# Run sums of sorted graph edges: products with selection matrices replaced by a recurrence along each partition

## Chip, cores and metric

The kernel runs on one core of a Trainium2 chip. The metric is the device time of one execution in microseconds (us). A kernel's time is the median of several runs.

## The reference

Four graph layers run over 100,000 nodes with 64 features and 50,000 edges (`src`, `dst`, the second sorted). Each layer normalizes the node rows (layer norm, then relu) and adds its result to `x`. Cut to what matters, with `seg` for a sum over the edges that share a node:

```
L0:  3 times:  h = seg(h[dst] / deg(src), by src);      x += mean of the 4 states
L1:  m = mlp(h)[src] * mlp_e(edge_attr) * scale;        x += norm(h + seg(m, by dst) * res) * gamma + beta
L2:  3 times:  h = seg(w(src, dst) * h[src], by dst);   x += mean of the 4 states
L3:  as L2, once more with its own start
```

So the core of the work is, nine times over, a segment sum: rows are gathered by one end of the edges and added up over runs of equal keys of the other end; and once the same with an MLP's messages.

## The kernel before

Edges are padded to E = 392 x 128 = 50,176 positions and sorted on the chip: `keys`, `tables` (counts of each node) and `ranks` find each edge's place in the order by source (a = 0) and by destination (a = 1); records are scattered into that order (`s_rec`, `d_rec`). Then a position is a row: tile t holds positions 128 t to 128 t + 127, one to a partition, and a row's sum is only wanted where its run of equal keys ends. Tiles go in 56 groups of seven (G = 7).

The stages follow one another, each a block with a barrier at its end; SyncE clears semaphores as each begins. In order: `keys`, `tables`, `ranks`, `first_hop` (layer 0, rows read in order from `s_rec`; beside it GpSimd scatters `d_rec`), two calls of `hop` for a = 0 (second and third hop; the third scatters into `nodes` and normalizes all nodes beside it, `base`), `mlp_layer`, then for two layers `between` and three calls of `hop` for a = 1, and a last `between` that scatters the output. The six hops for a = 1 are here the fourth to the ninth. In the fourth to the seventh some of the dense node work runs beside the sums (`dense`: two chunks of 14 rows to a partition, four normalizations each in a turn of eight groups). The sixth and the ninth hop store no table.

In a hop, GpSimd gathers one tile per indirect transfer (line 1431, 392 of them, four buffers of seven tiles); a buffer is free when its group has been summed. SyncE loads each group's 896 keys to every partition (448 KB) and a row of joins. VectorE's `select` (line 903) compares these keys with the partition's own, which gives a 128 x 128 matrix of zeros and ones for each tile. TensorE multiplies it with the gathered rows (line 961). Runs that cross from one tile into the next are carried by a second product (line 964), whose right side is the last rows of the tile before, copied out of PSUM by ScalarE (`hand_on`, line 973), so each tile waits for the one ahead. VectorE's `post` scales the sums into the next table (line 1466) and adds them to `acc` (line 1469), each in two instructions, since even and odd tiles lie in two banks. The dense work's statistics, roots, shifts and applications (`Norm`, lines 270 to 303) go back and forth between VectorE and ScalarE, between these.

In `mlp_layer` VectorE's order in one slot is `first` (line 1774, statistics, staging of indices), `second`, `ln_in.shift`, `finish`, `third`, `messages`, `ln_out.shift`, for groups of different age; `finish` waits for `ln_out.done` of an older group and begins with line 1809. ScalarE's order is `first` (root, 14 applications, two copies, then line 1734 when TensorE's line 1686 is done) and then seven `hand_on`, between which the root and the applications of `ln_out` stand. SyncE issues loads in order, in `first_hop` the record loads among those that feed the scatter of `d_rec`, which wait for a buffer that the scatter frees.

## Time and profile before

| what | value |
|---|---|
| median of 3 runs | 9868.09 us (9851.77 to 9874.03) |
| span of the profiled execution, first to last instruction | 9866.4 us |
| busy: PE, PEld, DVE, ACT, POOL | 6853.8, 5064.3, 5369.2, 3627.8, 6830.6 us |
| DMA | 916.11 MB, mean 93 GB/s over the span |

The runs lie within 22 us of one another, and the profiled execution's span is 1.7 us below their median. PE is TensorE's products and PEld its weight loads, DVE is VectorE, ACT ScalarE, POOL GpSimd, SP SyncE. A q behind an engine's name means its sequencer or the transfers that it issues. Where an engine waits, the profile names what ended the wait.

### The profile page before, as it was taken

To read this page: it belongs to the slowest core of one execution; us is meant where nothing else is said; L and a number is where in the kernel's file an instruction comes from. 1 tells how busy PE (TensorE), PEld (TensorE's weight loads), DVE (VectorE), ACT (ScalarE), POOL (GpSimd) and SP (SyncE) were. 2 spreads that over 40 slices of the span, in tenths; PEclk is the share of its full clock that TensorE was granted. 3 is DMA by queue.
4 is the path that set the end of the run, shared out by engine and by line. 5 is a ranking of instruction groups with operands and counts; after the bars stand their busy time and mean duration, and the time that the engine had idled before them with its cause. 6 is when DMAs were issued, how large, how long until landed. Compare 5 with 4: busy or idle time off the path is not lost. (4 is left out here: it accounts for less than half of the span.)

```text
span 9866.4 us, 117645 instructions
## 1 busy us (share of the span) xinstructions
PE 6853.8 (69%) x25794; PEld 5064.3 (51%) x25794; DVE 5369.2 (54%) x21149; ACT 3627.8 (37%) x11422; POOL 6830.6 (69%) x6677
## 2 busy tenths in 40 slices
PE   7599786707879744438888248888892588999700
PEld 4355443405768633326666237677671476777600
DVE  9799898804422333336666567676667775221210
ACT  0011111104421233335555557677675674111100
POOL 7777777777747777777777047676771576777777
PEclk9899999955555555555555555555555555555555
DMA  6222211237654333333333344444445554432211
GB/s 143 56 57 48 56 21 34 69 51 139 143 91 106 102 97 99 96 84 96 94 97 96 85 115 128 119 129 122 110 112 126 138 130 107 105 92 76 67 40 39
DMA packets 1874471, 916.11 MB, mean 93 GB/s; under 512 B 1662956, under 2 KB 1700904, under 8 KB 1873860
## 3 DMA queue, kind: packets, MB, share of 16 engines
q1 hardware_dynamic: 795544, 499.16, 18.8%
q0 software_dynamic: 213248, 215.45, 10.2%
q10 hardware_dynamic: 865196, 196.73, 9.6%
q14 instruction: 384, 3.15, 0.1%
q8 instruction: 99, 1.62, 0.1%
HBM read 629.66 MB, written 286.87 MB: 93 GB/s over the span
## 5 line engine op out<-in xcount | busy, mean ns | idle before, releaser
L1431 POOL DMA_INDIRECT work<-table,end_idx x3136 | 3162.0, 1008 | 1817.9 <-issue 935.3
L961 PE MATMUL bank<-work 128*128 128x64 f32 x7056 | 2424.6, 448 | 1342.2 <-DMA work<-table,end_idx 1231.1
L964 PE MATMUL bank<-work 32*128 32x64 f32 x7820 | 2681.3, 444 | 233.0 <-ACT work L973 229.6
L961 PEld LDWEIGHTS bank<-work 128*128 128x128 f32 x7056 | 1767.1, 311 | 1768.5 <-issue 1375.5
L964 PEld LDWEIGHTS bank<-work 32*128 32x128 f32 x7820 | 1946.1, 307 | 703.5 <-ACT work L973 265.5
L303 ACT ACTIVATE work<-work 128x64 f32<-128x64 f32 x5488 | 2098.5, 432 | 467.9 <-DVE work L294 405.4
L973 ACT ACTIVATE work<-bank 32x64 f32<-32x64 f32 x3920 | 847.7, 216 | 2461.7 <-PE bank L964 2074.1
L270 DVE BATCH_NORM_STATS2 work<-work 128x6 f32<-128x64 f32 x5488 | 740.2, 211 | 804.3 <-ACT work L303 733.8
L1660 POOL DMA_INDIRECT acc<-nodes,work x784 | 805.0, 1027 | 277.3 <-issue 224.4
L642 POOL DMA_INDIRECT acc<-node_tab,acc x784 | 769.6, 982 | 259.3 <-issue 259.3
L903 DVE TENSOR_TENSOR work<-work,skey_col 128x896 f32<-128x896 f32 x504 | 547.8, 1087 | 137.8 <-ACT work L973 59.1
L667 ACT ACTIVATE work<-bank 128x392 f16<-128x392 f32 x392 | 173.5, 495 | 1188.6 <-PE bank L715 1138.4
L294 DVE SCALAR_TENSOR_TENSOR work<-work 128x14 f32<-128x14 f32 (+1 forms) x504 | 86.7, 172 | 956.2 <-ACT work L289 679.3
L1466 DVE TENSOR_TENSOR work<-bank,rdeg 128x256 f32<-128x256 f32 (+1 forms) x560 | 191.6, 384 | 755.5 <-DMA work<-table,end_idx 365.7
L1469 DVE TENSOR_TENSOR acc<-acc,bank 128x256 f32 (+3 forms) x896 | 302.0, 378 | 419.7 <-DMA work<-table,end_idx 284.6
L733 PE MATMUL bank<-work 128*128 128x392 f16 x1552 | 517.1, 333 | 0.0
L734 PE MATMUL bank<-work 128*128 128x392 f16 x1552 | 516.1, 333 | 0.0
L1153 POOL DMA_INDIRECT d_rec<-work,d_put x392 | 413.2, 1054 | 138.5 <-issue 119.2
L715 PE MATMUL bank<-acc 128*128 128x392 f16 x1568 | 308.9, 342 | 287.1 <-DVE work L788 287.1
L1958 POOL DMA_INDIRECT nodes_out<-work x392 | 400.0, 1020 | 141.0 <-issue 119.1
L1420 POOL DMA_INDIRECT nodes<-work,scat_idx x392 | 414.5, 1057 | 119.4 <-issue 115.1
L650 POOL DMA_INDIRECT s_rec<-work,acc x392 | 397.0, 1013 | 134.3 <-issue 120.0
(167 smaller groups left out, 8212.0 us busy)
## 6 DMA issues: line engine op xcount, KB each, us to landing
work<-skey SPq DMA_DIRECT2D x560, 448.0 KB
table<-work ACTq DMA_DIRECT2D x336, 224.0 KB, 3.3
work<-table,end_idx POOLq DMA_INDIRECT x3136
work<-xd SPq DMA_DIRECT2D x84, 448.0 KB
nodes<-zeros ACTq DMA_DIRECT2D x8, 3136.0 KB, 35.7
work<-lowrow SPq DMA_DIRECT2D x196, 128.0 KB, 3.0
work<-in_x SPq DMA_DIRECT2D x56, 448.0 KB, 3.7
nodes<-work ACTq DMA_DIRECT2D x56, 448.0 KB, 3.4
```

Of the source, the lines that this page charges most:

```text
L270: ins = nc.vector.bn_stats(self.bs[:, j, :], rows[:, j, :])
L303: ins = nc.scalar.activation(to[:, j, :], rows[:, j, :], func, scale=self.r[:, j:j + 1], bias=self.b[:, j:j + 1])
L642: nc.gpsimd.indirect_dma_start(looked[:, a, t, :], None, node_tab, bass.IndirectOffsetOnAxis(ap=node_idx[:, a, t:t + 1], axis=0)).then_inc ...
L733: nc.tensor.matmul(x_[:, 0:NHI], w, big[b % 2][:, h, :], start=False, stop=False)
L734: ins = nc.tensor.matmul(x_[:, 0:NHI], w, rest[b % 2][:, h, :], start=False, stop=h == 1)
L903: nc.vector.tensor_tensor(sel, kr, bcast(skey_col[:, a, bass.ds(g * G, G)], P), ALU.is_equal).then_inc(s_sel, 1)
L961: ins = nc.tensor.matmul(o, sel[:, k, :], rows[:, k, :], start=True, stop=not before)
L964: ins = nc.tensor.matmul(o, self.join[b % 2][:, k, :], self.inn[(b + k + 1) % 2], start=False, stop=True)
L973: nc.scalar.activation(self.inn[(b + k + 1) % 2], o[self.TOP:P, :], ACT.Copy).then_inc(self.s_in, 1)
L1420: nc.gpsimd.indirect_dma_start(to_nodes, bass.IndirectOffsetOnAxis(ap=scat_idx[:, a, t:t + 1], axis=0), tb[g % 2][:, k, :], None, bounds_c ...
L1431: nc.gpsimd.indirect_dma_start(got[b][:, k, :], None, source, bass.IndirectOffsetOnAxis(ap=idx[:, t:t + 1], axis=0)).then_inc(got_in[b].se ...
L1660: nc.gpsimd.indirect_dma_start(pair[b][:, r * G + k, :], None, nodes, bass.IndirectOffsetOnAxis(ap=gidx[b % 4][:, r, k:k + 1], axis=0)).th ...
```

## The change

A sorted position now belongs to partition position // 392 and tile position % 392, so that runs go along a partition's tiles. The records, the table and `xd` are read and written by partition, as contiguous pieces (`by_partition`). `Sums`, `select`, `load_keys`, the joins and `Order` are gone. In their place, VectorE runs two recurrences over the tiles, both held in PSUM (`Scan.group`): the running sum of the present run (multiplied by `same_run`, 0 where a key differs from the one ahead), and the sum of all rows with the partition's first key (`first_run`). `Runs` finds these flags group by group as records arrive, a run's length so far with a small scan, and from it 1/degree. Runs that cross from one partition to the next get their sums in one extra tile of 128 rows (`FIX`), from one product of TensorE with the matrix `follows` at the stage's end (`Scan.keep`, `carry`, `crossed`); that tile has its own normalization, table rows, scatter and place in `xd`. `Places` finds, once for each order, at which positions a node's sum is complete. `tables` computes for each node where its sum will stand, which `assemble` did for each edge. Table stores of the hops move from ScalarE's queue to SyncE's; VectorE's loops are written out. `post` needs one instruction where it had two.

The core of the diff:

```diff
+            def group(self, dve, g, fields, at):
+                a, c, cols = self.a, self.c, slice(g * G, g * G + G)
+                keys = kc[:, a, g * G + 1:g * G + G + 1]
+                c.do(nc.vector.tensor_copy(end_idx[:, a, cols], fields[:, :, at]))
+                c.do(nc.vector.tensor_copy(keys, fields[:, :, 0]))
+                c.wait()
+                c.do(nc.vector.tensor_tensor(same_run[:, a, cols], keys, kc[:, a, g * G:g * G + G], ALU.is_equal))
+                c.do(nc.vector.tensor_scalar(first_run[:, a, cols], keys, kc[:, a, 1:2], None, ALU.is_equal))
+                if g == 0:
+                    nc.vector.tensor_scalar(self.diag, ident[:], kc[:, a, 1:2], None, ALU.mult).then_inc(self.s_firsts, 1)
+                c.wait()
+                c.do(nc.vector.tensor_tensor_scan(self.count[:, cols], same_run[:, a, cols], ones[:, 0:G],
+                                                  self.count[:, g * G - 1:g * G] if g else 0.0, ALU.mult, ALU.add))
+                c.wait()
+                c.do(nc.vector.reciprocal(rdeg[:, a, cols], self.count[:, cols]))
...
+        class Scan:
...
+            def at(self, t):
+                return self.banks[t // G % len(self.banks)][:, t % G * C:(t % G + 1) * C]
+            def rows(self, g):
+                return self.banks[g % len(self.banks)][:, 0:GC].rearrange("p (k d) -> p k d", k=G)
+            def group(self, dve, g, rows):
                 for k in range(G):
-                    t, o = g * G + k, self.out(b, k)
-                    before = reused(i, b, 1) or k > 0
-                    if before and k == 0 and len(self.pairs) == 1:
-                        wait_apart(pe, ph.sem("passed_pe"), (self.s_in, t))
-                    ins = nc.tensor.matmul(o, sel[:, k, :], rows[:, k, :], start=True, stop=not before)
-                    if before:
-                        pe.wait_ge(self.s_in, t)
-                        ins = nc.tensor.matmul(o, self.join[b % 2][:, k, :], self.inn[(b + k + 1) % 2], start=False,
-                                               stop=True)
-                    ins.then_inc(self.s_tile, 1)
-            def hand_on(self, act, i, b, g, k):
-                if reused(i, b, 1) or k:
-                    act.wait_ge(self.s_tile, g * G + k)
-                    o = self.out(b, k - 1) if k else self.out(b - 1, G - 1)
-                    nc.scalar.activation(self.inn[(b + k + 1) % 2], o[self.TOP:P, :], ACT.Copy).then_inc(self.s_in, 1)
-            def summed(self, n):
-                return self.s_in, n * G
+                    t = g * G + k
+                    if t:
+                        dve.wait_ge(self.s_sum, 2 * t - 1)
+                    nc.vector.scalar_tensor_tensor(self.at(t), self.at(t - 1), same_run[:, self.a, t:t + 1], rows[:, k, :],
+                                                   ALU.mult, ALU.add).then_inc(self.s_sum, 1)
+                    if t:
+                        dve.wait_ge(self.s_sum, 2 * t)
+                    nc.vector.scalar_tensor_tensor(self.first, rows[:, k, :], first_run[:, self.a, t:t + 1], self.first,
+                                                   ALU.mult, ALU.add).then_inc(self.s_sum, 1)
+            def summed(self, groups):
+                return self.s_sum, groups * 2 * G
+            def keep(self, dve):
+                dve.wait_ge(*self.summed(NG))
+                nc.vector.tensor_copy(self.tail, self.at(T - 1))
+                nc.vector.tensor_copy(self.head, self.first).then_inc(self.s_kept, 1)
+            def carry(self, pe):
+                pe.wait_ge(self.s_kept, 1)
+                nc.tensor.matmul(self.carried, follows[:, self.a, :], self.tail, start=True, stop=True
+                                 ).then_inc(self.s_carry, 1)
+            def crossed(self, dve, to, sem):
+                dve.wait_ge(self.s_carry, 1)
+                nc.vector.tensor_tensor(to, self.carried, self.head, ALU.add).then_inc(sem, 1)
...
-        def select(a, g, kr, sel, s_sel):
-            nc.vector.tensor_tensor(sel, kr, bcast(skey_col[:, a, bass.ds(g * G, G)], P), ALU.is_equal
-                                    ).then_inc(s_sel, 1)
-        def load_keys(sp, a, g, keys_all, sem):
-            sp.dma_start(keys_all.rearrange("p k e -> p (k e)"),
-                         skey[a].unsqueeze(0)[:, bass.ds(g * (G * P), G * P)].to_broadcast([P, G * P])
-                         ).then_inc(sem, 16)
...
+                    rows(0)
+                    rows(1)
+                    for g in range(RD):
+                        d_record(g)
+                    rows(2)
+                    for g in range(RD, 2 * RD):
+                        d_record(g)
+                    for g in range(NG):
+                        if g + 3 < NG:
+                            rows(g + 3)
                         if g + 2 * RD < NG:
                             d_record(g + 2 * RD)
-                    for g in range(2 * RD):
-                        d_record(g)
-                    rows(0)
-                    rows(1)
-                    order.landed(sp)
-                    groups(sp, load)
...
+                    def arrive(g):
                         dve.wait_ge(s_rec_in[g % NB], g // NB * 16 + 16)
                         ln.stats(Chain(dve, s_dve, g * Norm.STEPS), got[g % NB], g)
+                        runs.group(dve, g, rec[g % NB], 2)
                         ln.shift(dve, g)
-                    statistics(0)
+                    scan.begin(dve)
+                    runs.begin(dve)
+                    arrive(0)
                     for g in range(NG):
-                        dve.wait_ge(s_kr[g % 2], g // 2 * 16 + 16)
-                        if g >= 2:
-                            dve.wait_ge(*sums.summed(g - 1))
-                        select(0, g, kr[g % 2], sel[g % 2], s_sel)
                         if g + 1 < NG:
-                            statistics(g + 1)
+                            arrive(g + 1)
+                        else:
+                            runs.link(dve)
                         if g:
                             post(g - 1)
+                        if g == NG - 1:
+                            runs.degrees(dve)
+                        runs.c.wait()
+                        if g == 0:
+                            runs.keep_firsts(dve)
+                        if g >= NB:
+                            dve.wait_ge(s_tab, g - (NB - 1))
+                            dve.wait_ge(s_acc, g - (NB - 1))
+                        ln.done(dve, g)
+                        scan.group(dve, g, got[g % NB])
+                    scan.keep(dve)
                     post(NG - 1)
-                    dve.wait_ge(s_acc, 2 * NG)
-        def hop(a, source, idx, to_table=None, to_nodes=None, dense=None, ordered=None, base=False):
+                    scan.crossed(dve, acc_fix[:], s_fix)
+                    dve.wait_ge(s_fix, 1)
+                    nc.vector.tensor_scalar(tb_fix, acc_fix[:], rdeg[:, 0, T:T + 1], None, ALU.mult).then_inc(s_fix, 1)
+                    dve.wait_ge(s_acc, NG)
...
+                    scan.begin(dve)
+                    if places:
+                        place.find(dve)
+                    for g in range(NG):
+                        i, b = divmod(g, TURN)
+                        if base and g:
+                            base_sum(g - 1)
                         if dense is not None:
-                            assert all(c.n == 5 + 4 * Norm.STEPS for c in nd)
-                    sums.start(dve)
-                    if order is not None:
-                        dve_turns(dve, turn)
-                    else:
-                        turns(dve, NT, turn)
-                    if dense is not None:
-                        nln[1].shift(dve, NT * 4 - 1)
-                    post(NT - 1, TURN - 1, NG - 1)
+                            stage_of_chunk(i, b % 2, b // 2)
...
+                    def stage(g):
+                        dve.wait_ge(s_rec[g % 4], g // 4 * 16 + 16)
+                        for r in range(2):
+                            ins = nc.vector.tensor_copy(gidx[g % 4][:, r, :], rec[g % 4][:, :, 1 - r])
+                        ins.then_inc(s_stage, 1)
+                        runs.group(dve, g, rec[g % 4], 2)
...
+                    def sums(i, b, g):
+                        runs.c.wait()
+                        dve.wait_ge(s_msg, g + 1)
+                        if g >= 2:
+                            dve.wait_ge(s_o, g - 1)
+                        scan.group(dve, g, msg[b % 2])
...
                             messages(i, b - 1, g - 1)
                         if age(i, b, 2):
                             ln_out.shift(dve, g - 2)
-                    sums.start(dve)
+                        if age(i, b, 1):
+                            sums(i, b - 1, g - 1)
...
```

In `hop` VectorE's order for group g is now: `base_sum` of the group ahead, `stage_of_chunk` of the dense work, `base_stats`, `post` of group g - 1, the shifts, the wait for the gathered rows, `scan.group` of g; at the end `scan.keep`, `post`, `fix` (the crossing tile) and `finish_chunk`. SyncE's order is the table store of g - 1, then dense loads and stores. ScalarE has only the roots, applications and stores of the dense and base work.

## Rows read from the trace of the kernel before

**Rows 1.** Windows by stage: us, busy us of PE, PEld, DVE, ACT, POOL, clock, DMA.

```profile
2180.00:2811.60 631.60, 487.70 (x1570) 391.67 (x1570) 249.21 (x1135) 269.22 (x841) 413.22 (x392) 0.50 0.69 129
2811.60:3341.20 529.60, 484.20 (x1570) 391.59 (x1570) 136.90 (x299) 84.68 (x392) 382.12 (x392) 0.50 0.48 100
4382.00:5524.20 1142.20, 936.32 (x2966) 686.30 (x2966) 687.87 (x2750) 645.67 (x1904) 804.96 (x784) 0.50 0.34 91
5771.90:6346.30 574.40, 485.83 (x1566) 390.91 (x1566) 390.52 (x1598) 392.07 (x1232) 404.80 (x392) 0.50 0.48 124
6346.30:6914.90 568.60, 485.83 (x1566) 390.88 (x1566) 390.07 (x1598) 392.06 (x1232) 403.96 (x392) 0.50 0.49 125
6914.90:7470.90 556.00, 485.54 (x1566) 390.95 (x1566) 355.50 (x1486) 392.05 (x1232) 415.68 (x392) 0.50 0.39 105
7723.30:8293.80 570.50, 485.86 (x1566) 390.90 (x1566) 389.94 (x1598) 392.08 (x1232) 405.75 (x392) 0.50 0.49 125
8293.80:8806.50 512.70, 485.06 (x1566) 391.00 (x1566) 129.72 (x282) 84.68 (x392) 377.83 (x392) 0.50 0.39 101
8806.50:9331.90 525.40, 485.38 (x1566) 390.96 (x1566) 96.81 (x170) 84.70 (x393) 392.77 (x392) 0.50 0.27 74
```

**Rows 2.** The page, part 1: busy time, share of the span, instructions.

```profile
PE 6853.8 (69%) x25794; PEld 5064.3 (51%) x25794; DVE 5369.2 (54%) x21149; ACT 3627.8 (37%) x11422; POOL 6830.6 (69%) x6677
```

**Rows 3.** Timeline of the fourth hop: start us, us, engine, line; idle before it.

```profile
5773.76 0.94 POOL L1431 DMA_INDIRECT work<-table,end_idx  x1 [0.30 <-issue]
...
6003.73 0.69 DVE L1466 TENSOR_TENSOR work<-bank,rdeg 128x256 f32<-128x256 f32 x2
...
6018.04 1.09 DVE L903 TENSOR_TENSOR work<-work,skey_col 128x896 f32<-128x896 f32 x1 [4.22 <-ACT work L973]
...
6018.37 1.58 POOL L1431 DMA_INDIRECT work<-table,end_idx  x1 [0.30 <-issue]
```

**Rows 4.** Timeline where stages meet: the bracket is the idle time before.

```profile
428.06 0.17 DVE L873 MEMSET work<- 64x128 f32 x1 [50.62 <-PEq L437]
...
2812.36 0.98 POOL L1431 DMA_INDIRECT work<-table,end_idx  x1 [89.31 <-POOLq L1113]
...
6346.93 0.94 POOL L1431 DMA_INDIRECT work<-table,end_idx  x1 [38.88 <-POOLq L1314]
...
8807.13 0.94 POOL L1431 DMA_INDIRECT work<-table,end_idx  x1 [15.67 <-POOLq L1314]
```

**Rows 5.** Timeline of VectorE, one group of the MLP stage.

```profile
4908.73 0.17 DVE L294 SCALAR_TENSOR_TENSOR work<-work 128x7 f32<-128x7 f32 x1 [6.13 <-ACT work L289]
...
4911.14 1.87 DVE L270 BATCH_NORM_STATS2 work<-acc 128x6 f32<-128x64 f32 x14
...
4913.24 0.18 DVE L276 TENSOR_TENSOR work<-work 128x14 f32<-128x14 f32 x1
...
4913.45 0.23 DVE L278 SCALAR_TENSOR_TENSOR work<-work 128x14 f32<-128x14 f32 x1
...
4915.37 0.17 DVE L294 SCALAR_TENSOR_TENSOR work<-work 128x14 f32<-128x14 f32 x1
...
4915.45 0.62 DVE L1809 TENSOR_TENSOR work<-work,gamma_b 128x448 f32<-128x448 f32 x1
...
4927.76 0.17 DVE L294 SCALAR_TENSOR_TENSOR work<-work 128x7 f32<-128x7 f32 x1 [6.38 <-ACT work L289]
```

**Rows 6.** Groups by line and shape, whole span: busy us, mean ns of one.

```profile
L903 DVE TENSOR_TENSOR work<-work,skey_col 128x896 f32<-128x896 f32 x504 | 547.8, 1087 | 137.8 <-ACT work L973 59.1 <-DMA work<-skey 43.2 <-issue 22.4
...
L1801 DVE SCALAR_TENSOR_TENSOR work<-bank,res_col,acc 128x256 f32<-128x256 f32 x56 | 27.1, 484 | 3.0 <-DMA xd<-work 2.2
...
L1801 DVE SCALAR_TENSOR_TENSOR work<-bank,res_col,acc 128x192 f32<-128x192 f32 x56 | 22.9, 410 | 0.0
```

**Rows 7.** Timeline of ScalarE in the same group of the MLP stage.

```profile
4924.81 1.16 ACT L1734 ACTIVATE work<-bank,work 128x448 f32<-128x448 f32 x2 [3.44 <-PE bank L1686]
...
4927.52 0.21 ACT L289 ACTIVATE work<-work 128x7 f32<-128x7 f32 x1
```

More of the change, by code:

```diff
@@ L423, in tables @@
             tab = take(NC, 4)
+            last, part, off = take(2, NC), take(2, NC), take(2, NC)
             XR = 4
@@ L1096, in first_hop @@
             got = [r[:, :, RW:DW] for r in rec]
-            kr = [take(G, P) for _ in range(2)]
-            sel = [take(G, P) for _ in range(2)]
             tb = [take(G, C) for _ in range(2)]
-            sums = Sums("h", 0, [(2 * b, 2 * b + 1) for b in range(NB)])
+            tb_fix = take(C)
+            runs = Runs(0, take(T), bank[5], bank[4])
+            scan = Scan("h", 0, bank[0:NB], bank[7][:, 0:C], bank[6][:, 0:C])
             ln = Norm("h", G)
-            tail = cursor[0]
             drec = [take(G, DW) for _ in range(RD)]
-            order = Order(0)
-            sview = s_rec.rearrange("(g k p) f -> g p k f", k=G, p=P)
+            sview = by_partition(s_rec)
             fview = fe_nat.rearrange("(g k p) d -> g p k d", k=G, p=P)
-            view = table[0][0:E, :].rearrange("(g k p) d -> g p k d", k=G, p=P)
-            def groups(eng, body):
-                for g in range(NG):
-                    body(0, g, g)
+            view = by_partition(table[0][0:E, :])
             with nc.Block() as block:
@@ L1186, in _ @@
                 @block.tensor
                 def _(pe):
-                    order.turn(pe)
-                    def sum_group(i, b, g):
-                        pe.wait_ge(s_sel, g + 1)
-                        if g >= NB:
-                            pe.wait_ge(s_acc, g * 2 - 2 * (NB - 1))
-                        ln.done(pe, g)
-                        sums.add_up(pe, i, b, g, sel[b % 2], got[b % NB])
-                    groups(pe, sum_group)
+                    runs.firsts(pe)
+                    runs.crossing(pe)
@@ L1246, in hop @@
             got = [take(G, C) for _ in range(NB)]
-            kr = [take(G, P) for _ in range(2)]
-            sel = [take(G, P) for _ in range(2)]
             tb = [take(G, C) for _ in range(2)]
-            sums = Sums("h", a, [(2 * b, 2 * b + 1) for b in range(NB)])
+            sum_fix, tb_fix = take(C), take(C)
+            scan = Scan("h", a, bank[0:NB], bank[7][:, 0:C], bank[6][:, 0:C])
+            place = Places(a) if places else None
             if base:
@@ L1563, in _ @@
+                    scan.keep(dve)
+                    post(NG - 1)
+                    fix()
                     if base:
[L1564 to L1566 removed]
+                        base_sum(NG - 1)
                     if dense is not None:
@@ L1607, in mlp_layer, with slots @@
             h = [room(2 * TURN + k, C) for k in range(4)]
-            sel = [room(2 * TURN + 4 + k, P) for k in range(4)]
-            sums = Sums("m", 1, [(5, 6)])
-            ln_in, ln_out = Norm("mi", 2 * G), Norm("mo", G)
+            runs = Runs(1, take(T), bank[5], bank[4])
+            scan = Scan("m", 1, bank[5:7], bank[7][:, 0:C], bank[4][:, C:2 * C])
+            ln_in, ln_out, ln_fix = Norm("mi", 2 * G), Norm("mo", G), Norm("mf", 1)
             xt = bank[4]
             gb, bb = (t[:].unsqueeze(1).to_broadcast([P, G, C]) for t in (gamma_b, beta_b))
-            fview = d_rec.rearrange("(g k p) f -> g p k f", k=G, p=P)
-            oview = xd.rearrange("(g k p) f -> g p k f", k=G, p=P)
-            def slots(eng, body):
+            rview = by_partition(d_rec)
+            oview = by_partition(xd[0:E, :])
+            def slots(eng, body, unrolled=False):
                 def turn(i):
@@ L1620, in turn @@
                         body(i, b, i * TURN + b)
-                turns(eng, NT, turn)
+                if unrolled:
+                    for i in range(NT):
+                        turn(i)
+                else:
+                    turns(eng, NT, turn)
                 for b in range(3):
```

806 lines of the change are left out of this document (376 added, 430 removed).

## Prediction

> **What bounds the kernel now.** I read the stages first: the windows cut where SyncE clears semaphores, which opens every stage. In each `hop` GpSimd is busy 378 to 416 us with 392 gathers [rows 1], and the page counts POOL and PE alike at 69% of the span [rows 2], so the question in each stage is which of the two ends last. The timeline answers for GpSimd: a gather takes 0.94 us and 0.30 us until the next is issued [rows 3], so 392 of them need 392 x 0.944 = 370 us busy and 119 of issue, 489 us, even if nothing disturbs them; in the ninth hop they are busy for 393, 23 us over the 370. The reader should see why: a gather that starts while VectorE runs the 896-wide compare of `select` (two inputs in SBUF) takes 1.58 us instead of 0.94 [rows 3]. The products of `Sums` follow with about 485 us of PE in each hop [rows 1], just under that, so there they cost mostly a tail: GpSimd stands idle 38.9 us at the end of the fourth hop, which has a dense part, and 15.7 at the end of the eighth, which has none [rows 4].
>
> Two stages differ. In the first hop GpSimd is done 89.3 us before the next stage [rows 4]: there the chain of products (PE 488 us in a 632 us stage [rows 1]) ends last. In the MLP stage it is a loop of latencies: VectorE's 7-wide `shift` comes at 4908.73 and 4927.76 [rows 5], a period of 19.03 us, and 56 x 19.03 = 1066 of the stage's 1142 us.
>
> **The scan's price.** No row shows VectorE writing PSUM or this recurrence, and it is the term on which all hangs: two `scalar_tensor_tensor` of 64 columns for each of 392 tiles, in ten stages. The nearest rows are L1801, the same instruction from PSUM with a pointer scalar and an SBUF tensor: 484 ns for 256 columns, 410 for 192 [rows 6], 1.16 ns a column; for 64 columns that is 262 ns, and I take 277, a little of the slope going to the fixed part. Behind an instruction on which it does not depend, the next one starts before that one's end, even where it carries a wait that is already met: L294 takes 0.17 us, and L1809 starts 0.08 us after L294's start [rows 5]. Behind one on which it does depend it starts 0.03 us after the end (L276 at 4913.24 for 0.18, L278 at 4913.45). In `Scan.group` each instruction depends on the one two back, so a pair costs 2 x (0.277 - 0.083) = 0.39 us: 2.72 us for a group of seven tiles, 152 us a hop. Bounds: 0.27 us, if both go at the pitch of `bn_stats` (14 in 1.87 us, 0.134 each [rows 5]); 0.62 us, if nothing overlaps, 2 x (0.277 + 0.035). I stay at 0.39 because L1801 is nearest in kind.
>
> **Part by part.**
>
> *Dense hops*, the fourth to the seventh (574, 569, 556 and 571 us [rows 1]). GpSimd: the excess over 370 is 35 us in the fourth. The two-input work that can cause it is 56 `select` of 1.09 us [rows 6], 61 us, and 84 dense operations of the same width (six per turn and chunk, 7 turns, 2 chunks), 92 us; so `select` owns 61/153 of it, 14 us, and its removal leaves 21. The scan has one tensor in SBUF and one in PSUM, as L1466 has, beside which no gather here grew; I charge it nothing, and if it were as bad as `select` it would be 20 us a hop. GpSimd then ends at 370 + 21 + 119 = 510 us (517 in the sixth, whose busy time is 416). VectorE: 391 us busy [rows 1], minus `select` 61, minus the four half-width operations 56 x 1.36 = 76 (0.69 for L1466's two [rows 3], as much for L1469's), plus two whole-width ones 56 x 1.1 = 62, plus 26 for the gaps of 0.035 us in the chains and for extra waits, plus the scan 152: 494 us, under 510. GpSimd stays the bound with 3% to spare; from a pitch of (510 - 342)/392 = 0.43 us on it is VectorE. Tail, estimated from these durations: landing 3.5 us, one group's scan 2.7, `post` 1.1, the crossing tile 1, two `finish_chunk` 2.2, the store 4 and the stage's end, in all 16; and 5 for VectorE's in-order waits on gathers. 531, 531, 538 and 531 against 2270: -140 us.
>
> *Hops without a dense part.* The excess is 8 us in the eighth and 23 in the ninth; only `select` is there to cause it, and it goes. Of their tails the last group's chain, 7 x 1.24 (485/392), gives way to a scan group and one more store: 4 and 5 us. -12 and -28. The second hop: excess 12; its 529.6 - 382 - 119 = 28 us of waits and tail against 16 in the eighth, 12 more, and 4 of tail; `Places` puts some ten 392-wide operations in front (+3, VectorE has room): -25. The third hop issues 784 indirect transfers before and after; `select` out, the crossing tile's scatter in: -7.
>
> *First hop.* GpSimd's 392 scatters last 413 + 119 = 532 us; `select`, again the only long two-input operation, owns about 35 of the 43 us excess, so 497. But the record loads sit behind `d_record` in SyncE's queue, which waits for scatters: the load of group 45 cannot be issued before scatter group 48 has landed. The scatters begin 632 - 532 - 89 = 11 us into the stage, so that is at 11 + 49/56 x 497 = 446 us; eleven groups follow at VectorE's pace of 7 us (statistics 2.0, `Runs.group` 1.05, `post` 1.0, scan 2.72, estimated from the durations above), then 12 us of landing and tail: 535 us against 632. -95, and at best, with GpSimd alone as the bound, -115.
>
> *MLP.* Here it matters what is queued behind the scan: `sums` stands between `ln_out.shift` and the next `first`, inside the loop, while VectorE idles 6.4 us ahead of that `shift` [rows 5]. From the 7-wide `shift` to the 14-wide one is 6.64 us; `select` leaves 1.0 (issued behind a `shift`), the scan adds 2.72 and `Runs.group` 1.05 (seven small operations, 0.1 each or 0.2 where dependent): 9.4. From there to the next 7-wide `shift` is 12.39 us; ScalarE's root at 4927.52 no longer waits behind two `hand_on` after 4924.81 + 1.16 [rows 7]: 10.9. Together 20.3 against 19.03: 56 x 1.27 = +71, and the crossing tile's normalization at the end +5: +76 us. GpSimd (17.5 us for 14 gathers, and stalls) only waits longer.
>
> *The rest.* The index arithmetic added to `tables`, some 20 us of VectorE, fits into the 50.6 us for which it idles there at the end [rows 4]; uncovered it would be +20, and it may stall a few gathers (+4). `assemble` is shorter (-4). The stages between layers alternate VectorE and ScalarE in the same order: 0. The crossing tile's last scatter: +2.
>
> Sum: -140 - 12 - 28 - 25 - 7 - 95 + 76 + 2 = -229 us. The profiled span is 9866.4 us, so 9637; the median of the runs, 9868.1, is 1.7 above the span: **9639 us**, 2.3% less.
>
> **Rivals.**
>
> *Nothing overlaps in the scan (slower).* At 0.62 us a pair a group costs 4.4 us. MLP: 56 x 1.65 = +92. Dense hops: VectorE 342 + 245 = 587 against 510, 77 x 3.5 (the sixth has no table store) = +270. First hop, eleven groups: +18. 9639 + 380 = 10020 us. It decides from a pitch of about 0.53 us on, where the sum is 9850. Against it stands the early start of L1809.
>
> The Trainium skill has a rule for it: "VectorE: DVE Perf Modes", section The DRAIN you can't avoid, lets the next operation start only when the pipe is empty; by it the pair would be 0.55 us or more and the sum 9890 us or more. The trace does not agree where operations have nothing unfinished to wait for (14 `bn_stats` in 1.87 us); for a chain through PSUM no row shows it.
>
> *PSUM output costs something, overlap holds.* A pair near 0.50: MLP +43, dense hops (342 + 196 - 510) x 3.5 = +98, first hop +8: 9788 us. No row speaks for or against it.
>
> *The MLP does not lengthen.* The product that ScalarE awaits in the loop (3.44 us [rows 7]) runs at a granted clock of 0.50, that is 1.2 GHz [rows 1]. With TensorE relieved of the sums the clock may be granted otherwise; at 2.4 GHz the loop loses 1.7 us, to 18.6: 56 x 1.7 = -95, 9544 us. Against it: in all nine stages of rows 1 the grant is 0.50, whatever PE's share.
>
> **How the numbers follow.** Forecast 0.66, its own range 9590 to 9710 (pitch 0.30 to 0.43, first hop 515 to 550, tails 5 us either way in a hop). Serial scan 0.12, dear PSUM output 0.12, MLP not longer 0.10. The range that leaves out 2 in 10 at most is 9560 to 9810. A change under 0.2%, 20 us, is about what a measurement of this kernel cannot tell from none. Faster: 0.66 + 0.10 and most of the 0.12 of dear output, 0.85; same 0.03; slower 0.12.
>
> **What would show it.** Right: scan instructions near 0.28 us that overlap; GpSimd's busy time in a hop down to 370 us, 385 to 400 in the dense ones; idle ends of 12 to 16 us; a first hop of some 535 us; the MLP's 7-wide `shift` every 20.3 us. Wrong: scan instructions that start only after the end of the one ahead; GpSimd waiting for VectorE's sums in the dense hops; gathers that stay long although `select` is gone; an MLP period at 19 or beyond 21 us.

## The result, and the profile after

| | before | after |
|---|---|---|
| median of the runs | 9871.06 us (4 runs) | 9552.85 us (4 runs, 9532.63 to 9558.68) |
| ratio | | 0.9675, 95% interval 0.9657 to 0.9693 |
| span of the profiled execution | 9866.4 us | 9530.9 us |

The change makes the kernel 3.25% faster, 318 us by the medians. The forecast was 9639 us, 229 us less; the result lies 7 us below the low end of its range, 9560. The direction and the main mechanism held, and the gain is larger than was worked out. The profiled execution of after is the shortest of its four, 20 us under the median. Its `tables` stage fell in the shorter of two rhythms (last section), which is the likely reason; the other three have no trace.

The windows of after, cut as in [rows 1] where SyncE clears semaphores (us, busy us of PE, PEld, DVE, ACT, POOL, clock, DMA): `tables`, first and second hop, MLP, fourth and sixth hop (two of the four dense ones), eighth and ninth.

```profile
15.80:418.40 402.60, 289.26 (x1588) 149.28 (x1588) 387.80 (x1612) 0.00 (x0) 257.31 (x252) 0.95 0.48 109
...
2166.60:2701.80 535.20, 2.07 (x6) 1.50 (x6) 376.26 (x2090) 148.90 (x449) 380.01 (x392) 0.50 0.42 101
2701.80:3200.30 498.50, 0.69 (x2) 0.50 (x2) 224.21 (x914) 0.00 (x0) 370.33 (x392) 0.50 0.20 52
...
4243.80:5396.70 1152.90, 455.58 (x1406) 296.92 (x1406) 810.87 (x3784) 534.80 (x1515) 797.93 (x784) 0.50 0.24 68
...
5645.70:6171.50 525.80, 0.69 (x2) 0.50 (x2) 468.98 (x2230) 277.83 (x840) 394.58 (x392) 0.50 0.35 86
...
6693.90:7220.00 526.10, 0.69 (x2) 0.50 (x2) 436.52 (x2162) 277.68 (x840) 395.20 (x392) 0.50 0.27 61
...
7996.60:8494.70 498.10, 0.69 (x2) 0.50 (x2) 221.04 (x903) 0.00 (x0) 370.04 (x392) 0.50 0.21 52
8494.70:8992.80 498.10, 0.69 (x2) 0.50 (x2) 191.27 (x846) 0.00 (x0) 370.06 (x392) 0.50 0.13 26
```

TensorE has almost left the hops, and GpSimd sets their length. In the second, eighth and ninth its 392 gathers are busy for 370 us, the undisturbed 392 x 0.944; with 119 us of issue and a tail of 9 that is the whole hop. In the four dense hops they take 391 to 395 us, and VectorE, at 437 to 469, stays under the hop's length.

The timeline of after where stages meet (the bracket is GpSimd's idle time before), answering [rows 4]: the starts of the ranks stage and of the second, fifth and ninth hop.

```profile
419.11 0.94 POOL L668 DMA_INDIRECT acc<-in_x,dst_idx  x1 [68.68 <-POOLq L440]
...
2702.54 1.04 POOL L1364 DMA_INDIRECT work<-table,end_idx  x1 [28.58 <-ACTq L1257]
...
6172.17 0.94 POOL L1364 DMA_INDIRECT work<-table,end_idx  x1 [12.12 <-POOLq L1257]
...
8495.37 0.94 POOL L1364 DMA_INDIRECT work<-table,end_idx  x1 [8.97 <-ACTq L1257]
```

The first hop's idle end falls from 89 to 29 us, the fourth's from 39 to 12, the eighth's from 16 to 9; that of `tables`, where GpSimd had ended last, is now 69.

The scan in the page's costliest groups (busy us, mean ns of one), and then the timeline of VectorE and of ScalarE for a group of the MLP, answering [rows 5, 7]:

```profile
L1050 DVE SCALAR_TENSOR_TENSOR bank<-bank,same_run,work 128x64 f32<-128x64 f32 x3920 | 1119.5, 286 | 1477.9 <-DMA work<-table,end_idx 1476.3
...
L1054 DVE SCALAR_TENSOR_TENSOR bank<-work,first_run,bank 128x64 f32<-128x64 f32 x3920 | 1090.9, 278 | 0.0
```

```profile
4758.32 0.17 DVE L296 SCALAR_TENSOR_TENSOR work<-work 128x7 f32<-128x7 f32 x1 [4.81 <-ACT work L291]
4758.51 0.29 DVE L1050 SCALAR_TENSOR_TENSOR bank<-bank,same_run,work 128x64 f32<-128x64 f32 x1
4758.71 0.28 DVE L1054 SCALAR_TENSOR_TENSOR bank<-work,first_run,bank 128x64 f32<-128x64 f32 x1
4758.90 0.28 DVE L1050 SCALAR_TENSOR_TENSOR bank<-bank,same_run,work 128x64 f32<-128x64 f32 x1
...
4767.40 0.17 DVE L296 SCALAR_TENSOR_TENSOR work<-work 128x14 f32<-128x14 f32 x1
...
4778.01 0.17 DVE L296 SCALAR_TENSOR_TENSOR work<-work 128x7 f32<-128x7 f32 x1 [4.73 <-ACT work L291]
```

```profile
4757.03 1.16 ACT L1653 ACTIVATE work<-bank,work 128x448 f32<-128x448 f32 x2 [3.44 <-PE bank L1610]
...
4765.46 0.21 ACT L291 ACTIVATE work<-work 128x14 f32<-128x14 f32 x1 [4.51 <-DVE work L285]
```

The price on which the forecast hung was right: 286 and 278 ns for 277, and a pair every 0.39 us (4758.51 to 4758.90); each instruction starts 0.19 to 0.20 us after the start of the one ahead, which takes 0.28 to 0.29. The MLP loop takes 19.69 us (4758.32 to 4778.01). Its first leg, from the 7-wide to the 14-wide `shift`, is 9.08 us and holds the scan; the second, back to the next 7-wide one, is 10.61. The forecast had 9.4 and 10.9.

### The profile page after: what moved, and what is told of

The parts are those of the page before. It is cut to its first block and busy times, and to the rows that moved or that the text cites. A ratio compares the mean times of both kernels' runs of the same rounds, so it can differ in the third digit from the quotient of the medians.

```text
span 9530.9 us, 75270 instructions
## 1 busy us (share of the span) xinstructions
PE 2006.3 (21%) x10154; PEld 1160.0 (12%) x10154; DVE 6312.0 (66%) x28302; ACT 2565.9 (27%) x7508; POOL 6626.8 (70%) x6679
## 5 line engine op out<-in xcount | busy, mean ns | idle before, releaser
L1364 POOL DMA_INDIRECT work<-table,end_idx x3136 | 3064.1, 977 | 1610.7 <-issue 861.3
L1050 DVE SCALAR_TENSOR_TENSOR bank<-bank,same_run,work 128x64 f32<-128x64 f32 x3920 | 1119.5, 286 | 1477.9 <-DMA work<-table,end_idx 1476.3
L305 ACT ACTIVATE work<-work 128x64 f32<-128x64 f32 x5491 | 1867.3, 426 | 398.5 <-DVE work L296 398.5
L1054 DVE SCALAR_TENSOR_TENSOR bank<-work,first_run,bank 128x64 f32<-128x64 f32 x3920 | 1090.9, 278 | 0.0
L291 ACT ACTIVATE work<-work 128x14 f32<-128x14 f32 (+2 forms) x507 | 108.1, 213 | 2761.3 <-DVE work L285 2761.3
L1146 POOL DMA_INDIRECT d_rec<-work,d_put x392 | 380.0, 969 | 136.0 <-issue 118.9
L758 PE MATMUL bank<-acc,work 128*128 128x392 f16 x1960 | 458.1, 332 | 0.0
L833 DVE SCALAR_TENSOR_TENSOR work<-bank,acc 128x392 f32<-128x392 f32 x784 | 407.0, 553 | 0.9 <-PE bank L765 0.8
L1862 DVE TENSOR_TENSOR work<-acc,work 128x896 f32 (+1 forms) x56 | 61.2, 1093 | 406.7 <-DMA work<-xd 398.1
L459 POOL DMA_INDIRECT work<-in_x,dst_idx x252 | 257.3, 1021 | 90.1 <-issue 76.5
```

The source lines that it names most:

```text
L305: ins = nc.scalar.activation(to[:, j, :], rows[:, j, :], func, scale=self.r[:, j:j + 1], bias=self.b[:, j:j + 1])
L758: ins = nc.tensor.matmul(x_[:, 0:NHI], same[b % 2][j][:, (k - j) * P:(k - j + 1) * P], high_hot[b % 2][:, j, :], start=j == 0, stop=j == k ...
L1050: nc.vector.scalar_tensor_tensor(self.at(t), self.at(t - 1), same_run[:, self.a, t:t + 1], rows[:, k, :], ALU.mult, ALU.add).then_inc(self ...
L1054: nc.vector.scalar_tensor_tensor(self.first, rows[:, k, :], first_run[:, self.a, t:t + 1], self.first, ALU.mult, ALU.add).then_inc(self.s_ ...
L1364: nc.gpsimd.indirect_dma_start(got[b][:, k, :], None, source, bass.IndirectOffsetOnAxis(ap=end_idx[:, a, t:t + 1], axis=0)).then_inc(got_i ...
```

## The experiments

**The scan ahead of the `shift` in the MLP.** The forecast saw VectorE idle ahead of the 7-wide `shift`, with the scan queued behind it. This run moves the scan into that time.

```diff
-                        if age(i, b, 2):
-                            ln_out.shift(dve, g - 2)
                         if age(i, b, 1):
                             sums(i, b - 1, g - 1)
+                        if age(i, b, 2):
+                            ln_out.shift(dve, g - 2)
```

> The changed kernel with one edit in the MLP stage: VectorE does the scan of a group ahead of the 7-wide shift instead of behind it. Theory A: the stage is a loop of latencies through VectorE and ScalarE (period 19.7 us in the changed kernel's profile), and the scan's 2.7 us stand in it although VectorE idles 4.7 us ahead of that shift. Then the loop falls to 17.0 us, GpSimd becomes the bound at 14 gathers of 1.02 us and 0.30 us of issue, 18.5 us a group, its 37 us of waits in this stage go, and the stage takes 1100 to 1115 us instead of 1152.8, the kernel about 9490 to 9510 us. Theory B: GpSimd or ScalarE alone already sets the period, VectorE's order is free: stage 1145 to 1155 us, kernel unchanged at about 9550.

Measured: 9432.98 us, ratio 0.9566 (0.9550 to 0.9582). The MLP's window, and the timeline of VectorE there:

```profile
4250.80:5299.50 1048.70, 455.58 (x1406) 296.90 (x1406) 825.10 (x3784) 534.75 (x1514) 751.24 (x784) 0.50 0.27 75
```

```profile
4757.06 0.17 DVE L296 SCALAR_TENSOR_TENSOR work<-work 128x7 f32<-128x7 f32 x1 [1.85 <-ACT work L291]
4757.71 1.09 DVE L1686 SCALAR_TENSOR_TENSOR acc<-acc 128x896 f32<-128x896 f32 x1 [0.48 <-DMA acc<-nodes,work]
...
4774.71 0.17 DVE L296 SCALAR_TENSOR_TENSOR work<-work 128x7 f32<-128x7 f32 x1 [1.85 <-ACT work L291]
```

Theory A's mechanism holds: the period is 17.65 us, and the instruction behind the `shift` now waits for gathers, so GpSimd is the bound. The size was too small, 104 us for 38 to 53: GpSimd's busy time itself fell from 798 to 751 us. The trace of after shows where the 47 us were. One of its gathers, under a VectorE instruction with two inputs in SBUF:

```profile
4746.66 1.05 DVE L1702 SCALAR_TENSOR_TENSOR work<-work 128x896 f32<-128x896 f32 x1
4746.72 1.81 POOL L1583 DMA_INDIRECT acc<-nodes,work  x1 [0.89 <-DVE work L1679]
```

In after's MLP 122 gathers take more than 1.0 us, 56.5 us more in all than 0.944 each. Every one of them begins under one of five such instructions (lines 1686, 1702, 1709, 1736, 1742) and ends 0.82 us after its end, as 4748.53 after 4747.71 here. With the scan moved, 56 such gathers and 9.5 us are left. The compare runs below test this.

**Nothing overlaps in the scan.** The first rival, made real: each scan instruction waits for the one directly ahead.

```diff
-                        dve.wait_ge(self.s_sum, 2 * t - 1)
+                        dve.wait_ge(self.s_sum, 2 * t)
...
-                    if t:
-                        dve.wait_ge(self.s_sum, 2 * t)
+                    dve.wait_ge(self.s_sum, 2 * t + 1)
```

> The changed kernel, but each of the two scan instructions waits for the one directly ahead, so that nothing overlaps in Scan.group. Theory A (the forecast's first rival, priced): a pair goes from 0.385 to 2 x (0.28 + 0.035) = 0.63 us, a group of seven tiles is 1.7 us longer. The MLP loop has it inside, 56 x 1.7 = +96 us. In the four dense hops VectorE waits only some 0.5 us a group for gathers, so 65 to 95 us each; the first hop +19, the others +2 each: in all +380 to +500 us, 9910 to 10050 us, slower than the kernel before. Theory B: in the dense hops GpSimd stays the bound and hides it; only the MLP and the first hop grow, +115 us, about 9650 us.

Measured: 9873.38 us, one run: the kernel before again. The scan in the timeline, and the windows of the MLP and the fourth hop:

```profile
5901.34 0.29 DVE L1050 SCALAR_TENSOR_TENSOR bank<-bank,same_run,work 128x64 f32<-128x64 f32 x1
5901.66 0.29 DVE L1053 SCALAR_TENSOR_TENSOR bank<-work,first_run,bank 128x64 f32<-128x64 f32 x1
5901.99 0.29 DVE L1050 SCALAR_TENSOR_TENSOR bank<-bank,same_run,work 128x64 f32<-128x64 f32 x1
```

```profile
4282.50:5531.30 1248.80, 455.60 (x1406) 296.88 (x1406) 882.78 (x3784) 534.71 (x1514) 789.78 (x784) 0.50 0.23 63
...
5780.40:6364.50 584.10, 0.69 (x2) 0.50 (x2) 538.55 (x2230) 277.75 (x840) 385.26 (x392) 0.50 0.32 77
```

A pair takes 0.65 us. The MLP grows by 96 us, as both theories had it, and the first hop by 21; the four dense hops by 58, 62, 29 and 58, against 65 to 95 each by theory A and none by B. VectorE becomes their bound, later than was thought: 584 us less 392 x 0.26 = 102 for the longer pairs is 482, so at the real pitch VectorE had some 44 us to spare in the fourth hop. In all the kernel is 320 us longer, between theory B's 115 and theory A's 380 to 500. The overlap of independent scan instructions is thus worth about the whole gain; it decides from a pitch of about 0.65 us on, not 0.53.

**Loops written out, in the kernel before.** The change writes VectorE's loops out, which the forecast had not priced. In before, the MLP's leg from 7-wide to 14-wide `shift` is 6.6 us in most groups and 9.9 to 10.2 at the ends of five of the seven turns of eight. Timeline of before there, VectorE and then ScalarE:

```profile
4870.62 1.09 DVE L903 TENSOR_TENSOR acc<-work,skey_col 128x896 f32<-128x896 f32 x1 [3.21 <-issue]
```

```profile
4877.04 0.21 ACT L289 ACTIVATE work<-work 128x14 f32<-128x14 f32 x1 [3.42 <-issue]
```

Both engines stand still for nothing that the trace shows but their jump back. First VectorE's loop alone was written out, then ScalarE's as well.

```diff
+                if unrolled:
+                    for i in range(NT):
+                        turn(i)
+                else:
+                    turns(eng, NT, turn)
...
-                    slots(dve, slot)
+                    slots(dve, slot, unrolled=True)
```

> The kernel before with one edit: VectorE's loop in the MLP stage, a loop of seven turns of eight groups on the engine, is written out as straight code. Theory A: in the profile of before the 7-wide shift follows the 14-wide one 6.6 us later in most groups but 10.0 us at each turn's end, and the end of the last turn takes 8 us more: VectorE's jump back costs 3.4 us and lies on the loop of latencies. Then the stage falls by 20 to 28 us from 1142.2 to about 1118, and that much of the missing MLP loss of the forecast is explained. Theory B: the 3.4 us belong to another engine's jump (ScalarE, TensorE or GpSimd keep their loops): stage 1138 to 1146 us, no change.

> The kernel before with the MLP's loops of both VectorE and ScalarE written out. With VectorE's alone the stage stayed at 1140 us, and the late instruction at a turn's end was ScalarE's root. Theory A: both engines jump back at the same point and either alone costs the 3.4 us; without both, the leg of 10.0 us at the turns' ends is 6.6 as elsewhere: 5 x 3.4 = 17 us, and some us at the end of the last turn, the stage 1115 to 1125 us. Theory B: the next engine's jump (TensorE, GpSimd, SyncE) shows in their place: stage 1135 to 1142 us.

Measured: with VectorE's alone the stage takes 1140.0 us (ratio of the times 0.9989, 0.9974 to 1.0004), with both 1119.1 (one run, 9861.41 us beside 9891.90 for before), and no leg is above 6.62 us. The timeline of ScalarE in the first, and the MLP's window in the second:

```profile
4684.91 0.21 ACT L289 ACTIVATE work<-work 128x14 f32<-128x14 f32 x1 [3.44 <-issue]
```

```profile
4392.10:5511.20 1119.10, 936.04 (x2966) 685.78 (x2966) 677.82 (x2750) 642.46 (x1904) 816.17 (x784) 0.50 0.34 93
```

So theory A of the first run fell and that of the second held: the two jumps run side by side, and ScalarE's alone keeps the loop waiting (VectorE's alone was not run). Without both the stage is 23 us shorter than before's 1142.2: 17 of them are the five long legs, and most of the rest is in the periods between, 18.90 us for 19.02. In after ScalarE still loops, but no period of its MLP is above 19.98 us: ScalarE stands idle 4.51 us for VectorE ahead of that very root (4765.46, above), long enough for its jump.

The Trainium skill, "Runtime: NRT & Kernel Launch", section Instruction fetch mechanics, says that a taken branch whose target is no longer at hand stops an engine until a page of instructions is fetched. The stop of 3.2 to 3.4 us agrees; no row here ties it to one fetch.

**A compare put back.** `select` left with the products. Here an unused compare of the same shape runs once a group in the three hops without dense or base work, ahead of VectorE's wait for gathers.

```diff
+                        if plain:
+                            dve.wait_ge(s_probe, max(g, 1))
+                            nc.vector.tensor_tensor(p_out[g % 2], p_in, bcast(rdeg[:, a, g * G:(g + 1) * G], P),
+                                                    ALU.is_equal).then_inc(s_probe, 1)
```

> The changed kernel with, in the three hops that have neither dense nor base work, one compare of 896 columns for each group (two inputs in SBUF, its result not used), as select was. Theory A: a long VectorE instruction with two inputs in SBUF is what lengthened gathers there. GpSimd's excess over 392 x 0.944 us, now 0.3, 0.0 and 0.0 us, comes back to some 8 to 23 us in each, and each of these hops is as much longer than its 498 us; the scan's own instructions stay free of it. Theory B: the excess came from something else that left with the products (their loads or their traffic): excess under 2 us, hops of 498 us.

Measured: 9574.66 us, one run. The windows of the eighth and ninth hop (the second, 499.2 us, is like the eighth), and a group of each in the timeline:

```profile
8010.60:8509.00 498.40, 0.69 (x2) 0.50 (x2) 278.18 (x960) 0.00 (x0) 370.24 (x392) 0.50 0.22 52
8509.00:9035.20 526.20, 0.69 (x2) 0.50 (x2) 248.39 (x903) 0.00 (x0) 398.15 (x392) 0.50 0.14 25
```

```profile
8200.19 0.94 POOL L1368 DMA_INDIRECT work<-table,end_idx  x1 [0.30 <-issue]
8200.30 1.08 DVE L1494 TENSOR_TENSOR work<-work,rdeg 128x896 f32<-128x896 f32 x1
...
8708.03 1.08 DVE L1494 TENSOR_TENSOR work<-work,rdeg 128x896 f32<-128x896 f32 x1
8708.44 1.49 POOL L1368 DMA_INDIRECT work<-table,end_idx  x1 [0.30 <-issue]
```

Neither theory: nothing in two hops, 28 us in the third. The rows say why. In the eighth the compare begins 0.11 us behind a gather's start and is over before the next; in the ninth a gather begins under it, in 55 of the 56 groups, and ends at 8709.93, 0.82 us after the compare's end at 8709.11. In the eighth that happens once. The next run moves the compare by half a microsecond, the other way in each hop: in the eighth ahead of the addition to `acc`, in the ninth (no table) behind one more product.

```diff
+                            if plain:
+                                compare(g)
                         nc.vector.tensor_tensor(acc[:, cols, :], acc[:, cols, :], scan.rows(g), ALU.add
                                                 ).then_inc(s_acc, 1)
...
+                        if plain and to_table is None:
+                            if g >= 2:
+                                dve.wait_ge(s_more, g - 1)
+                            nc.vector.tensor_tensor(p_more[g % 2], scan.rows(g), bcast(rdeg[:, a, cols], C), ALU.mult
+                                                    ).then_inc(s_more, 1)
+                            compare(g)
```

> The changed kernel with the unused compare of 896 columns again, in the eighth and ninth hop only, but moved by half a microsecond against the gathers: in the eighth it stands ahead of the addition to acc and not behind it (0.53 us earlier), in the ninth an unused product of 448 columns is put ahead of it (0.5 us later). Before this, the compare lengthened gathers by 0.2 us in all in the eighth and by 28 us in the ninth. Theory A: a gather waits only if the compare is still running when it begins, and then until the compare's end. In the eighth the compare began 0.11 us after a gather's start and ended just ahead of the next one; now it is running when a gather begins, for 0.55 us more: 56 x 0.55 = 31 us of excess, the hop 526 to 532 us. In the ninth it began 0.4 us ahead of a gather; now it begins behind one: excess under 3 us, the hop 498 to 502 us although VectorE does more. Theory B: the amount of two-input work counts, or the ninth hop is sensitive for another reason: ninth 526 us or more, eighth 498.

Measured: 9595.12 us, one run. The windows of the eighth and ninth hop, and the timeline:

```profile
8024.70:8550.50 525.80, 0.69 (x2) 0.50 (x2) 278.07 (x960) 0.00 (x0) 396.78 (x392) 0.50 0.19 49
8550.50:9053.90 503.40, 0.69 (x2) 0.50 (x2) 278.68 (x959) 0.00 (x0) 375.29 (x392) 0.50 0.12 26
```

```profile
8296.93 1.08 DVE L1483 TENSOR_TENSOR work<-work,rdeg 128x896 f32<-128x896 f32 x1
8297.35 1.48 POOL L1368 DMA_INDIRECT work<-table,end_idx  x1 [0.31 <-issue]
...
8820.59 0.95 POOL L1368 DMA_INDIRECT work<-table,end_idx  x1 [0.30 <-issue]
8820.65 1.08 DVE L1483 TENSOR_TENSOR work<-work,rdeg 128x896 f32<-128x896 f32 x1
```

The two hops change places, the ninth becoming 23 us shorter although VectorE does more in it. That is theory A: a two-input instruction costs what is left of it when a gather begins, and nothing when the gather began first. The ninth's 503.4 us are a little over the 498 to 502 expected: five of its gathers still begin 0.03 to 0.06 us behind the compare's start and take up to 1.87 us, 5 us in all. The Trainium skill, "SBUF — State Buffer", section Who interferes with whom, says that the order of issue decides which of the two engines is held, and that a two-input VectorE instruction meets GpSimd's reads; the rows agree for GpSimd. VectorE was hardly held: the compare takes 1.08 us in both rows and 1.16 at most.

**The recurrences in SBUF.** In the same three hops the scan's results are kept in SBUF, so that both its tensors lie there.

```diff
+            if dense is None and not base:
+                scan = Scan("h", a, [take(GC) for _ in range(NB)], take(C), bank[6][:, 0:C])
+            else:
                 scan = Scan("h", a, bank[0:NB], bank[7][:, 0:C], bank[6][:, 0:C])
```

> The changed kernel, but in the second, eighth and ninth hop the two recurrences are held in SBUF, not in PSUM; the other hops are as they were. Theory A: an instruction with two tensors in SBUF holds off gathers, and PSUM is what kept the scan harmless: gathers that begin in the 2.7 us of a group's scan are held, up to one scan instruction each (0.3 us, 2 or 3 gathers a group, 20 to 50 us of excess a hop) or up to the scan's end (110 us and more); hops of 518 to 610 us instead of 498. The pair's pitch, 0.385 us with PSUM, shows beside it whether PSUM costs the scan anything: 0.30 to 0.35 us if so. Theory B: short instructions leave GpSimd its turn: excess under 5 us, hops of 498 to 503 us.

Measured: 9589.63 us, one run. One pair of the eighth hop's scan, start to start, in the timeline:

```profile
8304.59 0.28 DVE L1050 SCALAR_TENSOR_TENSOR work<-work,same_run 128x64 f32<-128x64 f32 x1
...
8304.98 0.28 DVE L1050 SCALAR_TENSOR_TENSOR work<-work,same_run 128x64 f32<-128x64 f32 x1
```

The pair keeps its pitch of 0.39 us (means of 279 and 276 ns for 286 and 278), so PSUM costs the scan nothing. The three hops grow from 498 to 508 us each, GpSimd's busy time from 370 to 380: between the theories, some 0.2 us a group, so short instructions do leave GpSimd its turn, late.

**Record loads in another queue.** The forecast had the first hop end with loads that stand behind `d_record` in SyncE's queue. Here ScalarE issues them; the MLP edit stays in.

```diff
-                            sp.wait_ge(*scan.summed(g - (NB - 1)))
-                        sp.dma_start(rec[g % NB], sview[:, g * G:(g + 1) * G, :]).then_inc(s_rec_in[g % NB], 16)
...
+                            act.wait_ge(*scan.summed(g - (NB - 1)))
+                        act.dma_start(rec[g % NB], sview[:, g * G:(g + 1) * G, :]).then_inc(s_rec_in[g % NB], 16)
...
                         if g >= 2:
                             store(g - 2)
+                        if g + 3 < NG:
+                            rows(g + 3)
```

> The changed kernel with the MLP's scan ahead of the 7-wide shift (as in the run before, 1049 us for the stage), and in the first hop the record loads issued from ScalarE's queue, no longer behind d_record in SyncE's. Theory A (the forecast's queue argument): the loads of the last eleven groups wait for scatters, so VectorE's last groups come late and the stage stands 29 us after its last scatter. Moved, the stage ends with GpSimd: 8 us, 392 x 1.244 = 488 and 10 us of excess, and a tail of 8 to 12 us: 512 to 520 us instead of 535. Theory B: VectorE's own pace of some 7 us a group or the table stores end the stage: 530 to 540 us. The kernel 9410 to 9425 us by A, about 9433 by B.

Measured: 9454.75 us, ratio 0.9560 (0.9544 to 0.9576). The first hop takes 514.6 us, and GpSimd's idle time at its end is down from 29:

```profile
2684.86 1.04 POOL L1361 DMA_INDIRECT work<-table,end_idx  x1 [9.35 <-ACTq L1254]
```

The queue argument holds. The ratio was hardly below that of the MLP edit alone, so both ran again side by side.

> The changed kernel with the MLP's scan ahead of the 7-wide shift, once more, now on the same chip and beside the same runs of the kernel before as the next one. Expected as measured first: a ratio of 0.955 to 0.958.

> The same with the first hop's record loads in ScalarE's queue as well. Theory A: the 20 us by which the first hop was shorter in the profile (514.6 against 535.1 us) show in the time, 0.2% below the kernel beside it. Theory B: they are lost elsewhere, in gathers that meet VectorE at another point of their course: the same ratio within 0.1%.

Measured: 9462.88 us (0.9578, 0.9565 to 0.9591) and 9446.53 us (0.9563, 0.9550 to 0.9576). Four of the first one's five runs (9461.9 to 9469.0 us) lie above all five of the second's (9435.3 to 9449.3), the fifth (9440.5) among them, and the 16 us between the medians are near the 20.7 of the first hop (534.7 and 514.0); but the intervals of the ratios overlap, so theory A is likely and not settled. By the ratios to the kernel before, both edits make the changed kernel 1.2% faster.

## Why the forecast was right in kind and 86 us short

Stage by stage, the two profiled executions (us):

| stage | forecast | measured |
|---|---|---|
| dense hops, four | -140 | -170.4 |
| first hop | -95 | -96.4 |
| second, eighth, ninth | -25, -12, -28 | -31.1, -14.6, -27.3 |
| third hop | -7 | +2.7 |
| MLP | +76 | +10.7 |
| `tables` | +4 | -9.8 |
| all else | -2 | +0.7 |
| sum | -229 | -335.5 |

The forecast misses these two executions by 106 us: 65 in the MLP, 30 in the dense hops, 14 in `tables`, and 3 the other way in all the rest. What `tables` gave is luck (last section).

**The MLP is the step that failed**: +76 us were forecast, +10.7 came. Three terms were wrong, and they make up the 65 us.

- *The loop*, +71 forecast, +35 measured. Inside the turns its period goes from 19.02 to 19.67 us, over 53 groups, and not to 20.3. The leg through the scan is 9.08 us, not 9.4: `Runs.group` takes 0.9 us for 1.05, since its small operations overlap more than was estimated, and the scan stands 0.1 us closer behind the `shift` than `select` did. The other leg is 10.6, not 10.9.
- *The jumps*, put at nothing, -17. Five of before's 53 periods hold a jump and take 22.3 to 22.6 us; none of after's does. The rows on which the period of 19.03 rested lie inside a turn.
- *The ends of the stage*, +5 forecast, -7 measured: the first `shift` comes 1.6 us sooner after the stage's start, and from the 54th `shift` to the end it is 5.5 us less, although the crossing tile is in it.

The forecast read the order right, with `sums` inside the loop while VectorE idles; the first experiment is the proof, and worth more than that whole error.

**Dense hops**: the bound was right (GpSimd, 394.6 + 119 = 514 us in the fourth, for 510) and so was `select`'s share of the excess (25 us left, for 21; in before's timeline the fourth hop's gathers that begin under `select` are 14 us longer in all, as forecast). Too large was the tail with the in-order waits: 12 us in each hop for 21, 36 us over the four. No wait of VectorE's reached GpSimd, which follows from the 44 us that VectorE has to spare. **Hops without dense work**: gathers fell to 370 us as forecast; the tails are 9 us. **First hop**: 535.2 for 535, for the reason given, as the moved loads show. **Third hop**: `select` went and its transfers stayed as long, 795.9 us for 793.6. In after most of the time that transfers lose there falls to those that begin under line 1401 (a product of `acc`) and line 1427 (the normalization beside the hop), which both stood in before as well. But this hop takes 1034 to 1049 us in executions with the same code in it (after, `ahead` and `ahead_rows`), so one execution of each kernel does not tell +2.7 from -7.

**The rivals.** The serial scan does not happen by itself; its price, made real, was about 320 us and not 380, with a pair of 0.65 us. The rule that the forecast cites for it gives a pair of 0.55 us or more; the changed kernel measures 0.39, and the measurement decides. Dear PSUM output fell with the pitch of 0.39, the same in SBUF. "The MLP does not lengthen" named nearly the right time, 9544, by luck, from a cause that is not there: the clock is granted at 0.50 in the MLP as before, and ScalarE waits 3.44 us for the product as before.

## What to carry to other kernels

Look in a loop of latencies for the longest idle time and for what is queued behind the instruction that ends it: moving 2.7 us from one side of a 0.17 us `shift` to the other was worth 1.0 to 1.1% here. Take a loop's period over whole turns, not from one group, and look at every engine that jumps. A sum of busy times tells which engine is the bound, but what two-input work on VectorE costs GpSimd's gathers depends on which begins first, so a small shift of order can cost or give back 25 us a stage.

## What was not expected of the hardware

In `tables` 252 gathers run beside two compares of VectorE, the same in all kernels here. A few gathers into the stage they fall into one of two rhythms, which then holds as long as the compares run. Timeline of before, and of after:

```profile
199.75 1.40 POOL L456 DMA_INDIRECT work<-in_x,dst_idx  x1 [0.30 <-issue]
...
201.46 1.40 POOL L456 DMA_INDIRECT work<-in_x,dst_idx  x1 [0.31 <-issue]
```

```profile
200.07 1.02 POOL L459 DMA_INDIRECT work<-in_x,dst_idx  x1 [0.30 <-issue]
...
201.39 1.02 POOL L459 DMA_INDIRECT work<-in_x,dst_idx  x1 [0.30 <-issue]
```

A gather every 1.71 us or every 1.32, four or three of VectorE's pairs of 0.43 to 0.44 us. Neither belongs to a kernel: before with one loop written out showed the short one (its `tables` 377 us, for 412), the changed kernel with the MLP edit the long one (425 us, for 403). The windows of `tables` in before, and in the changed kernel with that edit:

```profile
15.60:428.00 412.40, 290.42 (x1588) 149.51 (x1588) 352.38 (x1599) 0.00 (x0) 330.12 (x252) 0.92 0.48 106
...
16.00:441.40 425.40, 289.90 (x1588) 149.45 (x1588) 378.21 (x1612) 0.00 (x0) 343.23 (x252) 0.91 0.47 103
```

Rhythm for rhythm the change makes `tables` longer, by 13 us in the long one and 26 in the short one (its added arithmetic takes 27 us at the end, where the forecast had it hidden in VectorE's idle time), not 10 shorter. Before was profiled in the long rhythm and after in the short one, which is the likely reason why the profiled executions differ by 335 us and the medians by 318. What picks the rhythm stays open.
